# Two banks for the transposed probabilities, and a new place for the small steps of a decoder layer

### What does this kernel compute?

```python
probs = jax.nn.softmax(logits + pos, axis=-1)
out = jnp.einsum('bhqk,bhkd->bhqd', probs, v)
...
x = _layernorm(x + _L0_attn_ref(x, ...), axis=-1)
x = _layernorm(x + _L0_xattn_ref(x, ctx_1024, ctx_1024, ...), axis=-1)
x = _layernorm(x + _L0_ffn_ref(x, ...), axis=-1)
```

### Which lines change?

The transposed probabilities alternate between banks 3 and 7 by the parity of the stage, and a transpose waits for the copy two stages back instead of the last one. Bank 7 (BN) was the turned output's; that now shares BX with the projection, and the turned tokens share BM with the queries and logits. The step offsets change: the copy of the turned output goes from step 8 to step 9 of its sequence and to the front of ScalarE's step, NORM from 11 to 12, TOKENS from 12 to 13, USE from 13 to 14 (and with it the routing of the first two batches by one step). Within a step, TensorE turns tokens before and projects after the transposed probabilities; VectorE takes the residual after the copy of the probabilities; ScalarE takes the log variance after that copy.

```diff
-GATHERED, BACK, TURN, TURNED, PROJ, LOG, NORM, TOKENS, USE = 6, 8, 9, 8, 10, 10, 11, 12, 13
+GATHERED, BACK, TURN, PROJ, LOG, NORM, TOKENS, USE = 6, 8, 9, 10, 10, 12, 13, 14
...
-BS, BX, BP, BO, BM, BN = (1, 4, 0), 2, 3, 5, 6, 7
+BS, BX, BP, BO, BM, BN = (1, 4, 0), 2, (3, 7), 5, 6, 7
...
             def transpose_probs(U):
                 pe.wait_ge(exp_done, U + 1)
-                if U >= 1:
-                    wait_probs(U - 1)
+                if U >= 2:
+                    wait_probs(U - 2)
                 for h4 in range(GH):
-                    last = nc.tensor.transpose(ps[BP][:, h4 * L:(h4 + 1) * L],
+                    last = nc.tensor.transpose(ps[BP[U % 2]][:, h4 * L:(h4 + 1) * L],
                                                probs[:, U % 3, h4 * L:(h4 + 1) * L], ident[:, :])
...
             def turn_outputs(B):
                 pe.wait_ge(on_ready, B + 1)
                 if B >= 1:
-                    pe.wait_ge(ont_out, B)
-                nc.tensor.transpose(ps[BN][:, 0:128], o_norm[:, B % 2, :], ident[:, :]).then_inc(ont_ready, 1)
+                    pe.wait_ge(mom_ready, B)
+                nc.tensor.transpose(ps[BX][:, 0:128], o_norm[:, B % 2, :], ident[:, :]).then_inc(ont_ready, 1)
 
             def output_projection(B):
                 pe.wait_ge(ont_out, B + 1)
-                if B >= 1:
-                    pe.wait_ge(mom_ready, B)
-                if B >= 1:
-                    pe.wait_ge(xt_out, B)
...
             def turn_tokens(B):
                 pe.wait_ge(x_norm, B + 1)
                 src = (x1_tok if B < NB else x2_tok)[:, B % NB, :]
-                pe.wait_ge(mom_ready, B + 1)
-                nc.tensor.transpose(ps[BX][:, 0:D], src, ident[:, :]).then_inc(xt_ready, 1)
+                pe.wait_ge(on_ready, min(B + 2, 2 * NB))
+                nc.tensor.transpose(ps[BM][:, 0:D], src, ident[:, :]).then_inc(xt_ready, 1)
 
             def use_tokens(B):
 
                 b = B % NB
                 pe.wait_ge(xt_out, B + 1)
-                pe.wait_ge(on_ready, min(B + 2, 2 * NB))
-                if B >= 1:
-                    read_tokens(B - 1)
...
                     turn_outputs(at_step(s, TURN))
+                if at_step(s, TOKENS) is not None:
+                    turn_tokens(at_step(s, TOKENS))
+                if 0 <= s - LT < STAGES:
+                    transpose_probs(s - LT)
                 if at_step(s, PROJ) is not None:
                     output_projection(at_step(s, PROJ))
-                if 0 <= s - LT < STAGES:
-                    transpose_probs(s - LT)
-                if at_step(s, TOKENS) is not None:
-                    turn_tokens(at_step(s, TOKENS))
...
-                if at_step(s, LOG) is not None:
-                    log_variance(at_step(s, LOG))
+                if at_step(s, TURN) is not None:
+                    turned_out(at_step(s, TURN))
                 if at_step(s, TOKENS) is not None:
                     tokens_out(at_step(s, TOKENS))
...
                     probs_out(s - LT)
+                if at_step(s, LOG) is not None:
+                    log_variance(at_step(s, LOG))
                 if at_step(s, GATHERED) is not None:
                     outputs_out(at_step(s, GATHERED))
-                if at_step(s, TURNED) is not None:
-                    turned_out(at_step(s, TURNED))
                 if at_step(s, LOG) is not None:
                     deviation(at_step(s, LOG))
                 if s < STAGES:
                     exps(s)
...
                     normalise(at_step(s, BACK))
+                if at_step(s, NORM) is not None:
+                    layer_norm(at_step(s, NORM))
+                if 0 <= s - LT < STAGES and probs_by_vector(s - LT):
+                    probs_out(s - LT)
                 if at_step(s, PROJ) is not None:
                     residual(at_step(s, PROJ))
-                if 0 <= s - LT < STAGES and probs_by_vector(s - LT):
-                    probs_out(s - LT)
-                if at_step(s, NORM) is not None:
-                    layer_norm(at_step(s, NORM))
```

More of the change, by code:

```diff
@@ L825, in turn_weights @@
                     pe.wait_ge(exp_done, STAGES - 2)
-                else:
-                    pe.wait_ge(ont_out, 2 * NB)
                 for n in range(HB):
@@ L988, in probs_out @@
                     act.wait_ge(pv_done, U - 2)
-                nc.scalar.copy(probs_t[:, U % 3, :], ps[BP][:, :]).then_inc(pt_out_a, 1)
+                nc.scalar.copy(probs_t[:, U % 3, :], ps[BP[U % 2]][:, :]).then_inc(pt_out_a, 1)
             def outputs_out(B):
@@ L1000, in turned_out @@
                     act.wait_ge(proj_ready, B - 1)
-                nc.scalar.copy(on_t[:, B % 2, :], ps[BN][:, 0:128]).then_inc(ont_out, 1)
+                nc.scalar.copy(on_t[:, B % 2, :], ps[BX][:, 0:128]).then_inc(ont_out, 1)
             def log_variance(B):
@@ L1023, in tokens_out @@
                 if B >= NB:
-                    nc.scalar.copy(x2_hi[:, b * L:(b + 1) * L], ps[BX][:, 0:D])
-                nc.scalar.copy(dst, ps[BX][:, 0:D]).then_inc(xt_out, 1)
+                    nc.scalar.copy(x2_hi[:, b * L:(b + 1) * L], ps[BM][:, 0:D])
+                nc.scalar.copy(dst, ps[BM][:, 0:D]).then_inc(xt_out, 1)
             def queries_out(B):
@@ L1214, in probs_out @@
                     dve.wait_ge(pv_done, U - 2)
-                nc.vector.tensor_copy(probs_t[:, U % 3, :], ps[BP][:, :]).then_inc(pt_out_v, 1)
+                nc.vector.tensor_copy(probs_t[:, U % 3, :], ps[BP[U % 2]][:, :]).then_inc(pt_out_v, 1)
             def normalise(B):
@@ L1254, in route @@
                     if q == 2:
-                        dve.wait_ge(ont_out, 2 * NB)
+                        dve.wait_ge(pt_out_a, probs_copied(STAGES - 1)[1])
                     if q == 3:
```

### What did one profiled run look like?

How to read it: one execution, slowest core, us unless ns; L and a number is a source line. 1 busy time by engine, 2 the same in 40 slices (tenths; PEclk the granted TensorE clock), 3 DMA queues, 4 the chain that set the end, 5 groups by cost and what they waited for, 6 DMA issues and landing times.

```text
span 297.2 us, 6022 instructions
## 1 busy us (share of the span) xinstructions
PE 259.1 (87%) x1912; PEld 203.1 (68%) x1912; DVE 201.8 (68%) x556; ACT 218.3 (73%) x593; POOL 140.6 (47%) x135
## 2 busy tenths in 40 slices
PE   4989999899999988888878549989998999999980
PEld 2589998677777765666655426458876888788860
DVE  2698736777777778666799993477897556845424
ACT  7462651877777789999889666778788888698850
POOL 4018003300011149574560000559999898699970
PEclk9999999999999999999999997999999999999996
DMA  6609310797323215666640000685664497496201
GB/s 121 170 9 412 105 44 4 176 275 227 99 64 90 83 39 123 162 181 174 172 132 2 0 3 3 158 201 164 197 169 120 124 234 194 127 241 183 85 0 35
DMA packets 52243, 37.94 MB, mean 128 GB/s; under 512 B 15794, under 2 KB 43124, under 8 KB 52212
## 3 DMA queue, kind: packets, MB, share of 16 engines
q1 hardware_dynamic: 52212, 37.57, 46.8%
HBM read 30.48 MB, written 7.08 MB: 126 GB/s over the span
## 4 chain that ended last, share of the span: by engine, by line
PE 54%; ACT 12%; POOL 12%; issue 10%; DVE 8%; DMA 1%; POOLq 1%; SPq 0%; DVEq 0%; ACTq 0%
PE bank L718 16%; POOL unit_lo L629 12%; PE bank L702 10%; PE bank L753 7%; ACT probs L980 6%; PE bank L763 5%; PE bank L735 4%; ACT probs_t L989 3%; PE bank L651 2%; PE bank L741 2%; PE bank L658 1%; DVE neg_max L1208 1%; DMA x_tok<-in_x 1%; PE bank L646 1%; PE bank L861 1%
## 5 line engine op out<-in xcount | busy, mean ns | idle before, releaser
L629 POOL TENSOR_TENSOR unit_lo<-unit,unit_hi 128x512 fp32r<-128x512 f32 x68 | 86.8, 1301 | 40.7 <-ACT unit_hi L1072 39.4
L980 ACT ACTIVATE probs<-bank,neg_max 128x128 f32<-128x128 f32 x256 | 73.2, 393 | 5.1 <-DVE neg_max L1208 4.9
L1339 DVE SCALAR_TENSOR_TENSOR scaled<-bank,roots 128x512 f32<-128x512 f32 x64 | 43.8, 687 | 28.7 <-PE bank L718 24.3
L1208 DVE TENSOR_REDUCE neg_max<-bank 128x4 f32<-128x512 f32 x64 | 43.9, 687 | 24.8 <-PE bank L741 20.9
L753 PE MATMUL bank<-ident,probs 128*128 128x128 f32 x256 | 39.9, 279 | 18.6 <-ACT probs_t L989 15.5
L1071 ACT ACTIVATE unit<-scaled 128x512 f32<-128x512 f32 x68 | 42.8, 630 | 17.5 <-DVE scaled L1339 17.0
L753 PEld LDWEIGHTS bank<-ident,probs 128*128 128x128 f32 x256 | 28.4, 141 | 28.7 <-ACT probs L980 17.4
L1072 ACT ACTIVATE unit_hi<-scaled 128x512 fp32r<-128x512 f32 x68 | 42.0, 617 | 0.0
L741 PE MATMUL bank<-k_bd,q_stk 128*128 128x512 f32 x64 | 34.0, 531 | 0.0
L702 PE MATMUL bank<-spread,rel_t 128*128 128x128 f32 x256 | 28.9, 275 | 0.0
L702 PEld LDWEIGHTS bank<-spread,rel_t 128*128 128x128 f32 x256 | 28.7, 192 | 0.1
(11 more groups left out here) (199 smaller groups left out, 462.5 us busy)
## 6 DMA issues: line engine op xcount, KB each, us to landing
roots<-root_dram SPq DMA_DIRECT2D x60, 256.0 KB, 4.5
q_stk<-q_dram SPq DMA_DIRECT2D x16, 128.0 KB, 3.0
k_bd<-k_dram SPq DMA_DIRECT2D x32, 64.0 KB, 2.6
incoming<-in_L_ffn_up_w SPq DMA_DIRECT2D x4, 512.0 KB, 4.9
q_stk<-qc_dram SPq DMA_DIRECT2D x16, 128.0 KB, 3.2
k_bd<-kc_dram SPq DMA_DIRECT2D x32, 64.0 KB, 2.5
incoming<-in_L_ffn_down_w SPq DMA_DIRECT2D x4, 512.0 KB, 4.1
k_dram<-k_hi SPq DMA_DIRECT2D x2, 512.0 KB, 3.4
```

The costliest lines, as they stand in the source:

```text
L629: nc.gpsimd.tensor_tensor(unit_lo[:, k % R], unit[:, k % 3], unit_hi[:, k % R], ALU.subtract).then_inc(lo_ready, 1)
L980: last = nc.scalar.activation(probs[:, U % 3, h4 * L:(h4 + 1) * L], ps[BS[U % 3]][:, h4 * L:(h4 + 1) * L], ACT.Exp, bias=neg_max[:, U % 4, ...
L1208: nc.vector.tensor_reduce(neg_max[:, U % 4, :], ps[BS[U % 3]][:, :].rearrange("p (h j) -> p h j", h=GH), AX.X, ALU.max, negate=True).then_ ...
L1339: ins = nc.vector.scalar_tensor_tensor(scaled[:, k % 3], h, 0.0, roots[:, n % ROOT_RING, c % ROOTS], ALU.max, ALU.mult)
```

### How fast was the old version?

| | before |
|---|---|
| median of 3 runs | 298.11 us (297.36 to 299.08) |
| time of the profiled execution | 299.01 us |
| its span | 297.2 us |
| TensorE matmul (PE) busy | 259.1 us (87%) |
| TensorE weight load (PEld) busy | 203.1 us (68%) |
| VectorE (DVE) busy | 201.8 us (68%) |
| ScalarE (ACT) busy | 218.3 us (73%) |
| GpSimd (POOL) busy | 140.6 us (47%) |
| chain that ended last | PE 54%, ACT 12%, POOL 12%, issue 10%, DVE 8% |
| exponentials of all stages (ACT L980) | first at 51.8 us, last at 179.5 us |

### Faster or slower?

The edit saved 3.4% of the run time.

| | before | after |
|---|---|---|
| median | 297.74 us (4 runs, 296.01 to 299.08) | 288.05 us (4 runs, 287.27 to 288.79) |
| profiled execution's time, its span | 299.01 us, 297.2 us | 288.79 us, 287.0 us |

The kernel is faster by 9.7 us: ratio 0.9655, 95% interval 0.9614 to 0.9696. The direction was forecast; the size was twice the forecast one and lies outside its range.

What follows compares the result with a forecast made beforehand. Attention engines in lockstep stages, none full, TensorE soon bounding self-attention. Self-attention 3.2 to 4.8 us, cross-attention 0 to 2, last stages 1 either way, expert part unchanged: about 4.6 less than 298.1, so 293.5 us, range 290.0 to 297.5.

Steps and rivals of the forecast that it cites:

- ScalarE's idle time before the copy of the turned output: Self-attention: ScalarE idles 1.22 us once per sequence, the exponentials come late, and TensorE's weight load then waits 0.74 us.
- 0.4 to 0.6 us off each of eight self-attention sequences: Self-attention: copy moved behind the exponentials and two banks save 3.2 to 4.8 us over eight sequences, each 7.83 us before.
- the rest of TensorE's work bounds the stage: Self-attention: after the saving, TensorE's remaining work stays and soon bounds the stage; TensorE was busy 18.27 of 20 us.
- 0 to 2 us in all of cross-attention: Cross-attention, eight sequences: little gain, 0 to 2 us, as ScalarE is busy 17.40 of 20 us, nearly back to back.
- The routing's later start: Last stages, 160 to 180 us, filled by VectorE's routing: starting two batches one step later changes perhaps 1 us either way.
- The way to the other side: Sixteen sequences: residual behind VectorE's 0.69 us copy delays log variance, costing 11 us; kernel ends near 304 us; slower 0.13.

### Why was the prediction right in direction and wrong in size?

The main cause of the 9.7 us is that two waits were taken out of a loop through ScalarE, TensorE and one PSUM bank. ScalarE no longer stands idle (1.22 us per self-attention sequence before, 0.17 after) in front of a copy that TensorE could release only a step later; and a transpose of probabilities no longer waits for the copy just before it. With the move of that copy alone the kernel took 291.55 us, 6.4 us less than before; with the whole change but one bank it took 295.57 us, 7.5 us more than with two. They overlap, so the two do not add up. One way through the runs by their ratios to before: the copy moved alone 0.9807; with the new step offsets and shared banks too, but projection, residual and log variance at their old places within a step, 0.969; with the second bank 0.9513; with the new places of those three, the whole change, 0.9655. The last step is a loss: with the three at their old places and all else of the change the kernel took 283.93 us.

What failed in the prediction is the size of terms in its sum. Cross-attention was put at 0 to 2 us and the last stages at 1 us either way; with the middle of 3.2 to 4.8 us for self-attention, that leaves them some 0.6 of the forecast 4.6 us. Stages 32 to 63 took 4.4 us less (62.28 in place of 66.65). The first two sequences of self-attention were counted as regular ones, at 0.4 to 0.6 us each, and gave 2.90 us together. The loss through the new order stood at nothing and was 4.1 us.

Point by point:

- *ScalarE's idle time before the copy of the turned output makes the exponentials late, and TensorE waits.* Right, and shown by moving it alone (291.55 us). The Trainium skill, PSUM — Partial Sum Buffer, section Engine vs sequencer instructions, says that ScalarE's queue is strictly first in, first out; the trace agrees: for 1.22 us the copy waited, and behind it the exponentials of a stage whose maxima had ended at 86.70 us; they started at 88.41 us.
- *0.4 to 0.6 us off each of eight self-attention sequences, 3.2 to 4.8 us.* The six regular ones gave 0.40 each (47.02 to 44.61 us), the low end, and that by luck: with projection, residual and log variance at their old places they gave 0.86 each (41.87 us), and the new places, which this term left out, took 0.46 of it back. The step that failed is the count: the first two sequences were taken for regular ones, and stages 0 to 8 alone gave 2.90 us (13.23 to 10.33). Moving the copy alone gave 1.8 of that (11.41 us), the second bank the other 1.1 (11.40 us with one bank and all else of the change); the new wait before the log variance first falls behind them. The whole of self-attention gave 5.3 us.
- *After that, the rest of TensorE's work bounds the stage.* Wrong for this change. In its chain of waits 4.0 us of the sequence looked at run off TensorE, from VectorE's copy of the probabilities over the residual and the log variance to the exponentials (86.11 to 90.15 us). TensorE's own work was worth 7.00 us per sequence, as the run with projection, residual and log variance put back shows, where every piece of that chain is TensorE's; the change reached 7.43. With the copy moved alone the step nearly held: 7.31 us, and all but 0.6% of the chain TensorE's.
- *0 to 2 us in all of cross-attention, since ScalarE works nearly back to back there.* Too little: a regular sequence went from 7.68 to 7.15 us. The 17.40 busy in 20 us were a mean over a window with a routing stall in it (one sequence there took 9.23 us). In regular sequences ScalarE was fuller than that, busy 14.31 of 15.36 us before and 20.96 of 21.46 after, so it does nearly bound them; but most of the 0.5 us a sequence in which it stood idle were to be had (0.2 us are left). The loop runs through ScalarE here too: with the copy moved alone stages 32 to 48 took 29.72 us in place of 30.68, most of the 1.34 us that the whole change gave there, and with the whole change but one bank TensorE waited 1.04 us per sequence for ScalarE's copy.
- *The routing's later start changes the last stages by perhaps 1 us either way.* Stages 48 to 63 took 3.03 us less. VectorE fills them in both kernels, busy 32.60 of 35.97 us before and 30.88 of 32.94 after: 1.7 us of its work went elsewhere. Moving the routing alone shortens this stretch as much in the profile (35.97 to 32.84 us) and yet gains nothing in the times (ratio 1.0009, 0.9972 to 1.0046). How much of the 3 us counts in the whole change stays open.
- *The way to the other side: the residual behind VectorE's copy delays the log variance and so the exponentials.* The loop is seen in the chain of waits after, and was given too little weight inside the main estimate, which had nothing for it. The new places of projection, residual and log variance together cost 4.1 us with two banks (283.93 to 288.05 us) and 5.8 us with one (289.80 to 295.57); how much of it is the residual's place alone is not shown. Its upper price of 0.69 us in each of sixteen sequences, 11 us, was too high. It is not what decided the direction.
- Two errors of opposite sign were thus in the sum: the gains were priced at 4.6 us where some 14 were to be had (297.74 less 283.93 is 13.8; the ratio 0.9513 gives 14.5), and the loss at nothing where it was 4.1.

### What carries over to other kernels?

In a kernel whose engines walk one list of steps in order, look for an instruction that waits for something issued a step later on another engine: it blocks everything behind it, and moving one such copy behind the exponentials gave 6.4 us of 297.9 here without any other edit. Price a second PSUM bank by the loop that the bank closes (transpose, copy, next transpose, with all that stands ahead of the copy in its engine's queue), not by the copy's duration, and don't take the regular period for the first stages. When a change frees one wait and reorders small parts as well, test the order apart: here the new places of three small parts gave 4.1 us back, and the chain of waits of the kernel after pointed at the new loop by itself.

### What was not expected of the hardware?

TensorE stands idle where VectorE's routing is thickest, and the granted clock falls there. Windows of the kernel after (stretch, length, busy us of PE, PEld, DVE, ACT and POOL with their instructions, then the granted clock, the DMA share and GB/s):

```profile
160.00:164.00 4.00, 3.11 (x33) 1.92 (x31) 3.73 (x29) 2.67 (x10) 0.00 (x0) 1.00 0.00 0
164.00:168.00 4.00, 1.05 (x5) 0.66 (x6) 3.79 (x16) 2.15 (x8) 0.00 (x0) 0.87 0.01 2
168.00:172.00 4.00, 4.00 (x27) 2.75 (x27) 3.33 (x13) 2.92 (x11) 0.00 (x0) 0.50 0.02 4
172.00:176.00 4.00, 3.73 (x32) 3.02 (x31) 1.42 (x5) 3.11 (x9) 1.27 (x1) 0.77 0.00 0
176.00:180.00 4.00, 4.00 (x15) 1.80 (x13) 0.82 (x2) 3.17 (x8) 1.26 (x1) 1.00 0.27 64
```

TensorE is busy 1.05 of 4 us between 164 and 168 us; in the next 4 us it is busy throughout at a granted clock of 0.50, the lower of its two levels, 1.2 of 2.4 GHz. A stage's four transposes of probabilities, 0.60 us at the full clock, took 1.12 us there:

```profile
167.81 1.12 PE L753 MATMUL bank<-ident,probs 128*128 128x128 f32 x4 [0.27 <-ACT probs L971]
```

The kernel before has a smaller dip of the same kind:

```profile
175.00:180.00 5.00, 2.08 (x13) 1.78 (x13) 4.37 (x19) 3.95 (x14) 0.00 (x0) 0.88 0.02 3
180.00:184.00 4.00, 4.00 (x34) 2.93 (x33) 0.69 (x1) 1.43 (x6) 0.00 (x0) 0.72 0.00 0
```

Length times missing clock adds up to 3.4 us in the rows after and to 1.7 us in those before, an estimate of the most that it can cost TensorE. So the dip explains no part of the gain; both kernels pay it, and the faster one no less.
